# Loads waited for one group at a time, and two small products moved to later steps

**Profiler page.** How to read it: one execution, slowest core, us unless ns; L and a number is a source line. 1 busy time by engine, 2 the same in 40 slices (tenths; PEclk the granted TensorE clock), 3 DMA queues, 4 the chain that set the end, 5 groups by cost and what they waited for, 6 DMA issues and landing times.

```text
span 438.6 us, 6840 instructions
## 1 busy us (share of the span) xinstructions
PE 347.5 (79%) x2234; PEld 306.3 (70%) x2234; DVE 309.4 (71%) x655; ACT 164.3 (37%) x382; POOL 182.1 (42%) x189
## 2 busy tenths in 40 slices
PE   2998598999798979995486793878968999999700
PEld 2797496888697968783245672768968999989600
DVE  3643346888279866985898788958826999978335
ACT  3344143444254434442332210022331777666200
POOL 2343244553544655336652225131660544333073
PEclk9999898999699999996979996958998999999965
DMA  8997992440000000410203000000127275661033
GB/s 287 357 149 209 319 374 113 165 166 1 2 0 1 0 1 1 153 41 0 96 1 96 0 2 1 0 5 0 49 80 257 87 220 179 219 189 63 30 78 102
DMA packets 31159, 44.90 MB, mean 102 GB/s; under 512 B 3884, under 2 KB 25880, under 8 KB 31128
## 3 DMA queue, kind: packets, MB, share of 16 engines
q1 hardware_dynamic: 30168, 41.88, 29.9%
q0 software_dynamic: 960, 2.62, 2.0%
HBM read 34.02 MB, written 10.49 MB: 101 GB/s over the span
## 4 chain that ended last, share of the span: by engine, by line
PE 28%; issue 25%; POOL 17%; DVE 15%; SPq 8%; DMA 3%; ACT 3%; POOLq 0%; DVEq 0%; ACTq 0%
PE psum L777 10%; PE psum L848 10%; SPq L447 7%; POOL w_lo L1193 7%; PE psum L761 3%; PE psum L813 3%; DMA rel_rows<-in_L_attn_rel_emb_dram 3%; POOL x_rows L1201 2%; DVE att_prod L430 2%; POOL att_prod L1218 2%; DVE agg L1373 2%; POOL w_lo L1173 2%; POOL rstd L1083 1%; PE psum L907 1%; PE psum L924 1%
## 5 line engine op out<-in xcount | busy, mean ns | idle before, releaser
L1193 POOL TENSOR_TENSOR w_lo<-w_raw,w_hi 128x512 fp32r<-128x512 f32 x24 | 33.4, 1396 | 64.1 <-ACT w_hi L676 64.0
L777 PE MATMUL psum<-conv_hi,patch_hi 126*128 126x258 f32 x180 | 55.9, 311 | 0.0
L1093 POOL TENSOR_TENSOR redsum<-redsum,cen 128x258 f32<-128x258 f32 x32 | 27.3, 852 | 64.1 <-ACT cen L572 64.1
L777 PE MATMUL psum<-conv_hi,patch_lo 126*128 126x258 f32 x180 | 52.8, 294 | 0.0
L777 PE MATMUL psum<-conv_lo,patch_hi 126*128 126x258 f32 x180 | 52.6, 292 | 0.0
L1279 DVE TENSOR_TENSOR patch_lo<-psum,patch_hi 126x384 fp32r<-126x384 f32 x72 | 31.9, 484 | 27.8 <-ACT patch_hi L562 27.6
L777 PEld LDWEIGHTS psum<-conv_lo,patch_hi 126*128 126x128 f32 x180 | 36.1, 200 | 0.0
L777 PEld LDWEIGHTS psum<-conv_hi,patch_hi 126*128 126x128 f32 x180 | 35.9, 200 | 0.0
L777 PEld LDWEIGHTS psum<-conv_hi,patch_lo 126*128 126x128 f32 x180 | 35.9, 199 | 0.0
L594 ACT ACTIVATE kv<-psum 128x512 f32<-128x512 f32 x36 | 21.6, 599 | 34.4 <-PE psum L848 34.4
L1295 DVE CUSTOM_DVE_ANT_0 junk<-cen 128x256 f32<-128x256 f32 x36 | 17.1, 474 | 23.1 <-ACT cen L572 23.1
(11 more groups left out here) (279 smaller groups left out, 1022.9 us busy)
## 6 DMA issues: line engine op xcount, KB each, us to landing
w_raw<-in_L_ffn_W_dram SPq DMA_DIRECT2D x14, 1024.0 KB, 5.8
lines<-in_x_dram SPq DMA_DIRECT2D x6, 1764.0 KB, 10.0
x_rows<-zeros SPq DMA_DIRECT2D x1, 3712.0 KB, 21.8
y_rows<-zeros SPq DMA_DIRECT2D x1, 3072.0 KB, 25.7
x_block<-x_rows SPq DMA_DIRECT2D x6, 256.0 KB, 4.3
y_rows<-y_block SPq DMA_DIRECT2D x6, 256.0 KB, 5.9
out_dram<-h SPq DMA_DIRECT2D x5, 128.0 KB, 1.8
conv_raw<-in_L_tok_conv_w_dram SPq DMA_DIRECT2D x1, 588.0 KB, 4.1
```

The source lines that it names most:

```text
L777: last = nc.tensor.matmul(dst, p, w, start=(m == 0), stop=(m == len(passes) - 1))
L1093: nc.gpsimd.tensor_tensor(redsum[:, w % 2, :], redsum[:, w % 2, :], cen[:, t % CEN_RING, :], ALU.add).then_inc(red_summed, 1)
L1193: nc.gpsimd.tensor_tensor(lo(u), raw, hi(u).bitcast(F32), ALU.subtract).then_inc(pool_lo_done, 1)
```

**Old kernel.**

| what | value |
|---|---|
| time, three runs | median 432.98 us (432.17 to 436.2) |
| span of the profiled execution | 438.6 us |
| TensorE matmul busy | 347.5 us (79%) |
| VectorE busy | 309.4 us (71%) |
| GpSimd, ScalarE busy | 182.1 us (42%), 164.3 us (37%) |
| chain that ended last | TensorE 28%, issue 25%, GpSimd 17%, VectorE 15%, SyncE's queue 8% |
| loads and stores of the main queue | 41.88 MB |

**Task.**

```python
pe = conv(pixel_values, conv_w, stride=14)                 # 6 x 6 patches, C = 256
red = grid.mean(axis=(3, 5))                               # one row per 3 x 3 window, 4 windows
q = _ln(red, la_ln_q_g, la_ln_q_b) @ la_wq
kv = _ln(win, la_ln_kv_g, la_ln_kv_b) @ la_wkv             # 9 patches of each window
local_out = red + softmax(q * scale @ k_) @ v_ @ la_proj_w + la_proj_b
gq = _ln(cls, ga_ln_q_g, ga_ln_q_b) @ ga_wq                # the class query: from weights alone
gkv = _ln(local_out, ga_ln_kv_g, ga_ln_kv_b) @ ga_wkv
cls_out = cls + softmax(gq * scale @ gk) @ gv @ ga_proj_w + ga_proj_b
patch_out = local_out @ mod_w + mod_b
h = concatenate([patch_out, cls_out])                      # 5 tokens
h = _layernorm(h + attention(h))                           # 16 heads, relative bias
h = _layernorm(h + experts(h))                             # top 2 of 8
```

**Change tried.**

- The one semaphore of the 26 late loads becomes nine, one for each group of loads, and each first user waits for its own group.
- The loads are issued in the order query, projection, class, then the three image-line loads of windows 2 and 3 (each once its buffer is free), then class keys/values, module, attention, class projection, gate and relative bias, and the zero stores last. The first image lines go ahead of three small loads.
- The class query moves from step 8 to step 16, the class keys with it from step 12 to step 20.
- The bias product of keys and values moves from step 0 to step 6, and takes its turn in the two result banks. The split of its weights on VectorE moves from step 0 to step 1.

```diff
-        CLASSQ = 8
+        CLASSQ = 16
+        BIAS_STEP = 6
...
             load(conv_raw[:], conv_w.rearrange("(h o) c y x -> o h (c y x)", o=P), first_loaded)
+            load_lines(0, 0)
             load(rows_in[0:E * J], b1.rearrange("e (j p) -> (e j) p", p=P), early_loaded)
...
-            load_lines(0, 0)
             load(wkv_raw[:], wkv.rearrange("(k p) n -> p k n", p=P), wkv_loaded)
             load_lines(0, 1)
             load_lines(0, 2)
...
-            load(rel_rows[:], rel[:, 0:2 * T - 1].partition_broadcast(P), late_loaded)
+            load_row("q_g", q_g, query_loaded)
+            load_row("q_b", q_b, query_loaded)
+            load_weight(wq_sb[:], wq, query_loaded)
+            load_row("proj_b", proj_b, proj_loaded)
+            load_weight(proj_sb[:], proj_w, proj_loaded)
+            load_row("class", class_emb, class_loaded)
+            load_row("gq_g", gq_g, class_loaded)
+            load_row("gq_b", gq_b, class_loaded)
+            load_weight(gwq_sb[:], gwq, class_loaded)
+            load_weight(gwk_sb[:], gwkv[:, 0:C], class_loaded)
+            for r in range(CS):
+
+                sp.wait_ge(patches_gathered, NP + CS * r + CS)
+                load_lines(1, r)
+            load_row("gkv_g", gkv_g, gkv_loaded)
...
+            load(rel_rows[:], rel[:, 0:2 * T - 1].partition_broadcast(P), rel_loaded)
             sp.wait_ge(zeros_made, 1)
             for scratch, cleared in ((x_rows, x_cleared), (y_rows, y_stored)):
...
-            for r in range(CS):
-
-                sp.wait_ge(patches_gathered, NP + CS * r + CS)
-                load_lines(1, r)
             sp.wait_ge(patches_gathered, NT)
...
             def kv_bias_product():
+                i = result_order.index(("kv_bias", 0, 0))
                 pe.wait_ge(kvb_widened, 1)
                 pe.wait_ge(wkv_loaded, 16)
+                pe.wait_ge(result_copied, i - 1)
                 for k in range(KC):
-                    last = nc.tensor.matmul(psum[:, RESULT_BANK[1], :], kvb_wide[:, k, :], wkv_raw[:, k, :],
+                    last = nc.tensor.matmul(psum[:, RESULT_BANK[i % 2], :], kvb_wide[:, k, :], wkv_raw[:, k, :],
                                             start=(k == 0), stop=(k == KC - 1))
-                last.then_inc(kv_bias_made, 1)
+                last.then_inc(projected, 1)
...
-                if s == 0:
-                    kv_bias_product()
-                if s == CLASSQ:
-                    pe.wait_ge(late_loaded, 16 * LATE)
...
+                if s == BIAS_STEP:
+                    kv_bias_product()
...
-                if s == 0:
+                if s == 1:
                     split_wkv()
...
                 if s == CLASSQ - 1:
-                    dve.wait_ge(late_loaded, 16 * LATE)
+                    dve.wait_ge(class_loaded, 16 * 5)
                     layer_norm_stats(row["class"][:], NW)
```

More of the change, by code:

```diff
@@ L236, in build @@
         wkv_loaded = sem("wkv_loaded")
-        late_loaded = sem("late_loaded")
+        query_loaded = sem("query_loaded")
+        class_loaded = sem("class_loaded")
+        proj_loaded = sem("proj_loaded")
+        gkv_loaded = sem("gkv_loaded")
+        mod_loaded = sem("mod_loaded")
+        gproj_loaded = sem("gproj_loaded")
+        qkv_loaded = sem("qkv_loaded")
+        gate_loaded = sem("gate_loaded")
+        rel_loaded = sem("rel_loaded")
         lines_loaded = [sem(f"lines_loaded_{r}") for r in range(CS)]
@@ L251, in build @@
         kvb_widened = sem("kvb_widened")
-        kv_bias_made = sem("kv_bias_made")
-        kv_bias_copied = sem("kv_bias_copied")
         wkv_split = sem("wkv_split")
@@ L378, in build @@
                     result_order.append((kind, w, 1))
+            if s == BIAS_STEP:
+                result_order.append(("kv_bias", 0, 0))
             turn_order += extras(s)
@@ L408, in build @@
         y_rows = nc.dram_tensor("y_rows", [SPARE, C], F32, kind="Internal").ap()
-        LATE = 26
         POOL_PAIRS = 3
@@ L447, in load, with load_row, load_weight @@
                 sp.dma_start(dst, src).then_inc(which, 16)
+            def load_row(name, src, which):
+                load(row[name][:], src.partition_broadcast(P), which)
+            def load_weight(dst, src, which):
+                load(dst, src.rearrange("(k p) n -> p k n", p=P), which)
             load(conv_raw[:], conv_w.rearrange("(h o) c y x -> o h (c y x)", o=P), first_loaded)
+            load_lines(0, 0)
             load(rows_in[0:E * J], b1.rearrange("e (j p) -> (e j) p", p=P), early_loaded)
@@ L456, in _ @@
             load_lines(0, 2)
[L457 to L464, removed]
@@ L465, in _ @@
-            for n, src in enumerate((abq, abk, abv)):
-                load(row["qkv_b"][:, n * C:(n + 1) * C], src.partition_broadcast(P), late_loaded)
-            load(rel_rows[:], rel[:, 0:2 * T - 1].partition_broadcast(P), late_loaded)
+            load_row("q_g", q_g, query_loaded)
[3 more added lines that the diff above has]
+            load_weight(proj_sb[:], proj_w, proj_loaded)
@@ new lines, in _ @@
+            load_row("class", class_emb, class_loaded)
[7 more added lines that the diff above has]
+            load_row("gkv_g", gkv_g, gkv_loaded)
+            load_row("gkv_b", gkv_b, gkv_loaded)
@@ new lines, in _ @@
+            load_weight(gwv_sb[:, :, H8:], gwkv[:, C:2 * C], gkv_loaded)
+            load_row("mod_b", mod_b, mod_loaded)
+            load_weight(mod_sb[:], mod_w, mod_loaded)
+            for n, (weight, bias) in enumerate(((aWq, abq), (aWk, abk), (aWv, abv))):
+                load_weight(qkv_w[:, :, n * C:(n + 1) * C], weight, qkv_loaded)
+                load(row["qkv_b"][:, n * C:(n + 1) * C], bias.partition_broadcast(P), qkv_loaded)
+            load_row("gproj_b", gproj_b, gproj_loaded)
@@ L468, in _ @@
+            load_weight(gproj_sb[:], gproj_w, gproj_loaded)
+            load_row("bg", bg, gate_loaded)
+            load_weight(wg_sb[:], Wg, gate_loaded)
+            load(rel_rows[:], rel[:, 0:2 * T - 1].partition_broadcast(P), rel_loaded)
             sp.wait_ge(zeros_made, 1)
@@ L597, in copy_result @@
                                          ).then_inc(result_copied, 1)
+                elif kind == "kv_bias":
+                    nc.scalar.activation(kv_bias[:], src, ACT.Copy).then_inc(result_copied, 1)
                 elif kind == "gquery":
@@ L613, in _ @@
                     patch_highs(s)
-                if s == 0:
-                    act.wait_ge(kv_bias_made, 1)
-                    nc.scalar.activation(kv_bias[:], psum[:, RESULT_BANK[1], :], ACT.Copy).then_inc(kv_bias_copied, 1)
                 if 0 <= s - KV_LAG < NT:
@@ L626, in _ @@
                         copy_result(kind, w, 1)
+                if s == BIAS_STEP:
+                    copy_result("kv_bias", 0, 0)
                 for item in extras(s):
@@ L824, in project @@
                     pe.wait_ge(cols_copied, 1)
-                else:
-                    pe.wait_ge(kv_bias_copied, 1)
                 bank = RESULT_BANK[i % 2]
@@ L846, in project @@
                     pe.wait_ge(class_keys_done, 1)
+                loaded, count = {"query": (query_loaded, 3), "gquery": (class_loaded, 5), "proj": (proj_loaded, 2),
+                                 "gkv": (gkv_loaded, 3), "mod": (mod_loaded, 2), "qkv": (qkv_loaded, 6),
+                                 "gproj": (gproj_loaded, 2)}.get(kind, (wkv_loaded, 1))
+                if w in (0, NW):
+                    pe.wait_ge(loaded, 16 * count)
                 for m, (p, m_w) in enumerate(passes):
@@ L904, in _ @@
             pe.wait_ge(xt_copied, T)
+            pe.wait_ge(gate_loaded, 16 * 2)
             for i in range(T):
@@ L1133, in _ @@
                         if w == 0:
-                            pool.wait_ge(late_loaded, 16 * LATE)
+                            pool.wait_ge(proj_loaded, 16 * 2)
                         nc.gpsimd.tensor_tensor(redp[:, w % 2, :], redp[:, w % 2, :], row["proj_b"][:], ALU.add
@@ L1315, in reduced_query @@
                 dve.wait_ge(rstd_done, VAR_ORDER.index(("red", w)) + 1)
+                if w == 0:
+                    dve.wait_ge(query_loaded, 16 * 3)
                 link(V.tensor_scalar(work[:], redsum[:, w % 2, 0:C], 1.0 / NP, rstd[:, w, NP:NP + 1], ALU.mult, ALU.mult))
@@ L1378, in take_qkv @@
             def take_qkv(w):
+                if w == 0:
+                    dve.wait_ge(qkv_loaded, 16 * 6)
                 dve.wait_ge(result_copied, copied("qkv", w, 1))
@@ L1446, in _ @@
                         if w == 0:
-                            dve.wait_ge(kv_bias_copied, 1)
+                            dve.wait_ge(result_copied, copied("kv_bias", 0))
                         link(V.tensor_tensor(work[:], q_sb[:, w % 2, :], kv_bias[:, 0:C], ALU.mult))
@@ L1472, in _ @@
                     if s == LOCAL_STEP[w] + 1:
+                        if w == 0:
+                            dve.wait_ge(gkv_loaded, 16 * 3)
```

(5 more changed lines are left out.)

**Outcome.** Slower: a run takes 0.56% more time than it did.

| kernel | median of its runs | median of the kernel before beside it | ratio, 95% interval |
|---|---|---|---|
| changed | 436.92 us (16 runs, 434.88 to 439.1) | 434.38 us (16 runs) | 1.0056 (1.0035 to 1.0076) |

The change makes the kernel 0.6% slower, about 2.4 us. The profiled executions say the opposite: a span of 436.0 us against 438.6 us before. In every run listed here the time is 1.7 to 1.9 us longer than the span of the same execution (437.88 us against 436.0 us in the profiled one). By that the first profile of the kernel before belongs to a time of about 440.4 us, above all its 16 measured times (432.17 to 437.89 us). Of 52 more executions of it, timed beside the experiments, one was as long (440.73 us) and the others took 431.55 to 436.36 us.

What follows compares the result with a forecast made beforehand. In the first 18 of 36 patch steps TensorE was taken as the bound, except where an engine waits for the shared load semaphore. Terms -8.0 + 0.6 + 2.0 - 0.9 = -6.3 us gave 426.7 us, range 420 to 433.

Steps and rivals of the forecast that it cites:

- the class work: Three layer norm operations and class keys, about 4 us of VectorE, moved to busier steps: 2 us lost, perhaps 0.9 us TensorE won.
- The stall for the last load: Step 8, TensorE's 5.31 us wait for the relative-position rows: 5.3 us removed, plus 1.1 us from the slow convolution behind it.
- The wait for the class norm: Step 8, right behind the load wait: TensorE's 1.56 us wait for the class layer norm, counted as 1.6 us removed.
- The class keys at step 20: Class keys, four steps after the class norms, priced only within about 4 us of VectorE work, 2 us of it lost.
- The bias product: Key/value bias product moved from the start (about 2.8 us on the path) to step 6 (3.4 us): net cost about 0.6 us.
- The image lines ahead of the zero stores: Second half: they bring nothing, as no patch gather waits for them there.
- a way to 437 us: Slower case: bias product and 4 us of class work on full engines, new load wait or lower clock; 0.06 slower by over 1%.

**Why the prediction was wrong.**

The forecast was 426.7 us (420 to 433), a gain of 6.3 us; measured was 436.92 us against 434.38 us, a loss of about 2.4 us. The main cause of the loss is the class work at its later place. With the nine semaphores and the new load order alone the kernel took 432.02 us; with the class norm, query and keys moved from steps 7 to 12 to steps 15 to 20 as well it took 435.38 us. That is 3.4 us lost, more than the 1.8 us that the loads won. Put back early in the changed kernel, the class work gave 2.3 us (434.58 against 436.92 us), so its cost lies between 2.3 and 3.4 us. Against the forecast, two steps carry most of the error: the price of the stall (4.5 us too much) and the class work (booked as a gain of 0.5 us in all, measured as a loss of 3.4 us).

1. **The stall for the last load, booked at 5.3 us and 1.1 us more at a lower clock: mis-sized.** Both were read from one execution, and it was an unusual one. Its span was 438.6 us, and a second profile of the same program had 431.2 us; of the 68 timed executions, one was as long as the first. In the second the same wait was 1.80 us and the convolution behind it took 1.82 us, not 2.97 us. The new load order and the nine semaphores, and nothing else, made the kernel 1.8 us faster (ratio 0.9958, 0.9938 to 0.9979), where 6.4 us had been counted. The traces give the same size: the step with the wait took 5.99 us in the second profile and 3.98 us without it. The numbers to see it were there beforehand: a span of 438.6 us beside times of 432.17 to 436.2 us.

2. **The wait for the class norm, booked as 1.6 us removed: it moved, and grew.** The class norm is made on VectorE, and TensorE stands at the turn that needs it. At step 8 it stood 1.56 us. At steps 15 and 16 VectorE has the scores and the softmax of the first window to do as well, and TensorE stands 3.01 us at step 16. In the profiles of the kernel with the new loads, without and with the class work late, steps 8 and 9 became 2.97 us shorter and steps 15 to 17 became 3.35 us longer. The forecast counted 2 us lost on VectorE and 0.9 us won on TensorE for the whole move; the signs were right, but the wait was booked as a pure gain beside them.

3. **The class keys at step 20: the step that the prediction did not look at.** It gave a price for VectorE work in general ("about 4 us of VectorE in all"), not for where in the order it lands. The stretch in which it read VectorE's load was 75 to 97 us, and step 20 begins at 108.31 us in the same profile. The four key operations (0.42 us each) stand ahead of the query norm of the second window, the one result that TensorE waits for there. Its wait grew from 2.43 us to 4.54 us: the norm started 1.1 us later in its step, and it took 1.0 us longer. The step grew from 9.01 to 10.47 us at nearly the same granted clock (0.83 and 0.84). At step 12, where the keys had been, they had cost nothing (4.82 us with them, 4.84 us without). With the keys late and the norm and query early, the kernel took 433.73 us against 432.02 us: 1.7 us, half of the class work's cost. Of the 3.4 us, the moved steps show 1.8 us in one pair of profiles; where the rest lies is not shown.

4. **The bias product, "a net cost of about 0.6 us": near in its sum, wrong in its parts.** With the product at step 6 (and the small loads first) the kernel took 435.53 us, with it at the start 435.38 us. It holds TensorE for 1.7 us at step 6, not 3.4 us: the forecast stayed near its length at the start, 3.62 us, and the same four matmuls take 1.88 us at step 6. Its absence brings 0.9 to 2.4 us at the start by the profiles, not 2.8 us; part of the gain is lost, as most matmuls of the first convolution then take 0.42 us instead of 0.28 us. That the two errors nearly cancel is luck.

5. **The first image lines ahead of the small loads: left out.** The three small loads now queue behind a load of 1764 KB. TensorE, which turns their rows before the first patch, waited 2.80 us for them (3.76 us in the profile of the same start with the class work early), and the split of the convolution weights follows on ScalarE and VectorE. With the small loads back in front, the copy of the first centred convolution started at 16.21 us instead of 17.95 us, and the median was 435.53 us instead of 436.92 us, a difference that the intervals don't separate. As to why they queue: the Trainium skill, "DMA: Bandwidth & Descriptors", section "Queues, rings and completion order", says that on each of the engines descriptors are consumed in ring order. The trace agrees, in that the rows issued at 3.19 us, behind the lines, were there only 6.7 us later.

6. **The image lines ahead of the zero stores "bring nothing": nothing in the traces speaks against it.** No profile has a wait of a patch gather for lines of the third and fourth window, in the old order or in the new.

The way from one kernel to the other in single edits, as differences of medians: -1.9 us for the loads (433.93 to 432.02 us), +3.4 us for the class work (to 435.38), +0.2 us for the bias product (to 435.53), +1.4 us for the order of the first loads (to 436.92). That is 3.0 us in all, where the ratio of the changed kernel to the one before says 2.4 us: its runs had 434.38 us beside them, so the small last terms are the least certain. The terms also depend on the order in which they are taken: with the class work early, the bias product and the first loads cost 2.6 us together (434.58 against 432.02 us), with it late 1.5 us.

The forecast had named a way to 437 us, which the measured time nearly meets: class work and bias product on full engines, and a new wait or a lower clock. Of its parts the class work came true, and so did a new wait for loads, at the start; the bias product cost next to nothing, so the close match of the number is in part luck. Both 437 us and the measured loss of 0.6% fall under "within 1%", which had a chance of 0.26, while 0.68 stood on faster by over 1%. Still open is how long the wait for the last load is in a usual execution, since only two were profiled, and whether the 1.4 us of the first loads is real.

**What to carry to other kernels.**

Before a wait is priced from a trace, lay the span of that execution beside the measured times: where it stands outside them, its waits may not be the usual ones, and a second profile of the same program shows it (here the wait was 5.31 us in the first and 1.80 us in the second). A wait that moves with the work it waits for is not removed. Work moved "off the critical path" is priced at its new place in the order of its engine: ask which result the other engines wait for next and whether the moved work stands ahead of it, not how busy the engine is on average. The length of an operation is taken from a row near the place it moves to (the bias product: 3.62 us at the start, 1.88 us at step 6). And a large load put ahead of small ones on one queue can delay what waits for the small ones (2.80 us here).

**What the runs showed that was not expected.**

- **One program, two executions, 7.4 us apart.** Of the kernel before, the last of the 26 late loads was issued at 36.04 and 35.91 us and landed after 11.11 and 7.53 us. Of the 7.5 us between the ends of the patch stage (193.48 and 186.00 us), 4.9 us lie in steps 7 and 8 (16.98 against 12.09 us), with the wait and the clock behind it; the rest is mostly steps that hold the same work at another clock: step 11 (7.83 against 6.70 us) and step 20 (9.94 against 7.78 us), and the other way round step 29 (7.72 against 9.30 us). The same thing happens within one execution. Windows of the second profile of before, steps 20 and 29, which hold the same work for two windows of patches:

```profile
101.67:109.45 7.78, 4.58 (x31) 3.78 (x30) 4.16 (x12) 2.41 (x6) 5.68 (x7) 1.00 0.01 2
...
147.39:156.69 9.30, 6.15 (x31) 5.33 (x30) 4.16 (x12) 2.52 (x6) 5.75 (x7) 0.82 0.00 0
```

  The clock falls from its level of 2.4 GHz to 1.2 GHz for part of a step, and the step gets 1.5 us longer (9.30 - 7.78). The same wait of about 2.4 us at step 20 kept the full clock in two profiles of four. The Trainium skill, "TensorE: Matmul & The Clock Gate", Part 1 on the clock gate, has activity as what releases the throttle, and calls the number of slow matmuls at the start of a kernel variable from run to run. The profiles show such a variation in the middle of a kernel too.

- **VectorE operations at double their time.** Moving the keys ahead of the query norm also made the norm longer. In the kernel with the new loads alone, the timeline has the norm's first two operations beside GpSimd's mean and subtraction:

```profile
102.03 0.35 DVE L1350 TENSOR_SCALAR work<-redsum,rstd 128x256 f32<-128x256 f32 x1 [0.64 <-POOL rstd L1115]
102.08 0.38 POOL L1161 TENSOR_SCALAR mu<-redsum 128x1 f32<-128x1 f32 x1
102.42 0.43 DVE L1352 TENSOR_TENSOR work<-work,row_q_g 128x256 f32<-128x256 f32 x1
102.57 0.62 POOL L1163 TENSOR_SCALAR redp<-redsum,mu 128x256 f32<-128x256 f32 x1
```

  With the class work late, they run beside GpSimd's bias sum and patch gather (timeline):

```profile
104.13 0.72 POOL L1167 TENSOR_TENSOR redp<-redp,row_proj_b 128x256 f32<-128x256 f32 x1
104.19 0.81 DVE L1350 TENSOR_SCALAR work<-redsum,rstd 128x256 f32<-128x256 f32 x1
104.82 0.72 POOL L1137 TENSOR_SCALAR patches<-lines 128x588 f32<-128x588 f32 x1
105.03 0.78 DVE L1352 TENSOR_TENSOR work<-work,row_q_g 128x256 f32<-128x256 f32 x1
```

  The two went from 0.35 and 0.43 us to 0.81 and 0.78 us. Counted from the centred copy of the step, the norm starts 1.12 us later (3.33 instead of 2.21 us) and takes 0.98 us longer to its end, and this is the whole growth of TensorE's wait (2.11 us). At step 11 the same two operations take 0.81 and 0.78 us even in the kernel with the new loads alone, beside the same bias sum and patch gather. So the double time comes with these GpSimd operations and not with the mean and subtraction, but no run took the GpSimd work away to show that it is the cause. The Trainium skill, "GPSIMD Engine Reference", section "1. Specifications", names contention with VectorE instructions in a 2-port mode or with two SBUF inputs.
